# Queries placed in two halves, recurrence inputs in two banks, rows in two loads, a bias added by TensorE

**Trace summary.** One profiled execution on the slowest core, in us unless ns is written; L12 is line 12 of the kernel. 1 busy time (PEld: TensorE's weight loads), 2 busy tenths in 40 slices (PEclk: granted clock), 3 DMA queues, 4 the chain that ended last, 5 costly groups with the idle time before them and its releaser, 6 DMA issues.

```text
span 195.7 us, 5297 instructions; the slowest of 8 cores (194.1 to 195.7 us)
## 1 busy us (share of the span) xinstructions
PE 172.9 (88%) x1887; PEld 121.9 (62%) x1887; DVE 146.7 (75%) x646; ACT 142.0 (73%) x512; POOL 17.0 (9%) x44
## 2 busy tenths in 40 slices
PE   7989689878998979999999987799799999979981
PEld 3566466466776757677666765467479767646750
DVE  0389698789997998889879978979370589569732
ACT  3169987169999998998999933499459779339840
POOL 8100011100111011000000132201100000100011
PEclk9999999999999999999999999999999999999998
DMA  6899999999700000000000000000000000000000
GB/s 103 201 252 292 288 201 357 365 342 352 290 10 5 0 2 3 0 3 0 3 3 3 0 3 0 2 3 0 0 2 3 0 3 0 5 0 0 3 0 25
DMA packets 3486, 15.29 MB, mean 78 GB/s; under 512 B 640, under 2 KB 2176, under 8 KB 2560
## 3 DMA queue, kind: packets, MB, share of 16 engines
q1 hardware_dynamic: 3456, 14.90, 25.2%
HBM read 14.83 MB, written 0.07 MB: 76 GB/s over the span
## 4 chain that ended last, share of the span: by engine, by line
PE 46%; ACT 20%; DVE 12%; DMA 9%; issue 7%; SPq 2%; POOL 1%; POOLq 0%; DVEq 0%
ACT probs L1347 14%; PE turned L1036 12%; DMA rows<-in_rows 9%; PE scores L1001 9%; PE mixed L1056 7%; PE chain_ps L1079 6%; ACT probs_t L1359 4%; DVE probs L1444 3%; PE scores L1079 3%; SPq L869 2%; PE scores L1230 2%; PE scores L953 2%; PE turned L1232 2%; DVE probs_t L1456 1%; POOL rstd L927 1%
## 5 line engine op out<-in xcount | busy, mean ns | idle before, releaser
L1347 ACT ACTIVATE probs<-probs,minus_max 128x256 f32<-128x256 f32 (+1 forms) x176 | 85.4, 489 | 17.4 <-DVE minus_max L1444 17.2
L1036 PE MATMUL turned<-ident_in,probs 128*128 128x128 f32 x336 | 48.7, 280 | 2.6 <-ACT probs L1347 1.7
L1036 PEld LDWEIGHTS turned<-ident_in,probs 128*128 128x128 f32 x336 | 36.5, 141 | 12.2 <-issue 4.8
L1347 ACT ACTIVATION_READ_ACCUMULATOR probs<-probs,minus_max 128x1 f32 x176 | 33.5, 191 | 0.0
L1359 ACT ACTIVATE probs_t<-turned 128x512 f32<-128x512 f32 (+1 forms) x50 | 27.9, 573 | 3.2 <-PE turned L1036 3.2
L1444 DVE CUSTOM_DVE_ANT_0 probs<-scores,bias 128x256 f32<-128x256 f32 x64 | 23.4, 419 | 2.9 <-PE scores L1001 2.7
L927 POOL TENSOR_TENSOR rstd<-moments,minus_half 128x1 f32<-128x1 f32 x21 | 11.5, 548 | 157.3 <-DVE moments L1475 157.3
L1456 DVE COPY probs_t<-turned 128x512 f32<-128x512 f32 (+1 forms) x38 | 24.2, 649 | 1.1 <-PE turned L1036 1.1
L937 PE MATMUL turned<-filler 128*128 128x384 bf16 x82 | 20.4, 358 | 1.2 <-POOL filler L901 1.2
L1444 DVE CUSTOM_DVE_ANT_0 probs<-scores,zeros 128x256 f32<-128x256 f32 x48 | 17.7, 417 | 0.9 <-PE scores L1016 0.5
L1444 DVE DVE_READ_ACCUMULATOR2_ANT minus_max<- 128x1 f32 x176 | 14.5, 82 | 0.0
(11 more groups left out here) (236 smaller groups left out, 267.0 us busy)
## 6 DMA issues: line engine op xcount, KB each, us to landing
bias<-in_bias SPq DMA_DIRECT2D x4, 2048.0 KB, 28.8
w_l<-in_w_l SPq DMA_DIRECT2D x2, 1024.0 KB, 16.2
rows<-in_rows SPq DMA_DIRECT2D x1, 1728.0 KB, 17.1
rows<-in_rows SPq DMA_DIRECT2D x1, 448.0 KB, 7.1
w_l<-in_w_l SPq DMA_DIRECT2D x1, 384.0 KB, 16.6
w_l<-in_early SPq DMA_DIRECT2D x1, 320.0 KB, 7.1
w_l<-in_early SPq DMA_DIRECT2D x1, 192.0 KB, 3.8
w<-in_w SPq DMA_DIRECT2D x1, 192.0 KB, 18.1
```

What stands on the lines that cost most here:

```text
L1036: last = pe.transpose(turned[:, half, q * S + c * P:q * S + (c + 1) * P], probs[gi % 2][:, 2 * half + q, c * P:(c + 1) * P], ident[:, :])
L1347: last = act.activation(out, out, ACT.Exp, bias=minus_max_of(a, s, m, slice(pos, pos + 1)), scale=-1.0, accum_out=sums[s][:, head(a, m, po ...
```

**Old kernel.**

| what | value |
|---|---|
| time, median of 3 runs (lowest to highest) | 197.91 us (197.77 to 198.36) |
| the profiled execution: its own time / span of its slowest core | 197.49 us / 195.7 us |
| spans of the cores | 194.1 to 195.7 us |
| PE / DVE / ACT / POOL busy | 172.9 / 146.7 / 142.0 / 17.0 us |
| chain that ended last, by engine | PE 46%, ACT 20%, DVE 12%, DMA 9%, issue 7% |

**Computes.**

```python
# L0: self-attention and cross-attention, 16 heads of width 8, then an MLP; three layer norms
z = _mha(x, x, Wq1, Wk1, Wv1, mask0, causal=True);      x1 = _layernorm(x + z, ...)
z = _mha(x1, context, Wq2, Wk2, Wv2, mask1, causal=False); x2 = _layernorm(x1 + z, ...)
...
# L1: the same, with biased projections; a wide feed-forward with two relus
q = (q_in @ wq + bq).reshape(b, ql, H, HD)...
ff = relu(relu(out @ ff_w1 + ff_b1) @ ff_w2 + ff_b2)
out = _layernorm(ff + out, ff_g, ff_b)
# L2: cross-attention with 8 heads of width 16, then a recurrence over the tokens
U = (xn @ W_in.T + b_in) @ Bmat
s = silu(s @ A.T) + u_t          # for each of 256 tokens
x = residual + states @ Cmat + mod
# L3: self-attention, cross-attention (16 heads), feed-forward with gelu
```

**Patch.** It does four things, and writes new order strings for the engines.

1. In layers 0 and 1 (16 heads, `blocks == 4`) the queries are placed by two instructions of two copies each; the scores of the first two groups wait for the first, those from the third group on for the second. Layer 3 did this before.
2. The two steps `l2_u`, which make the recurrence's inputs, write to PSUM banks 2 and 3 instead of both to bank 4, and TensorE's order at the end of the phase sets `l2_u` of lane 0 ahead of `l2_in` of lane 1.
3. The second load of rows is split: the 11 rows of layer 1 (704 KB) stay where they were, the 16 rows of layers 2 and 3 are loaded behind the layer-2 weights. Each use waits for its own part.
4. In layer 1's feed-forward the bias `l1_ff2b` is added by TensorE, as a product of the identity with the bias row into the same bank ahead of `ff2`; VectorE then needs one instruction instead of two dependent ones.

```diff
+L1_ROWS = 18
...
-SEEDED = {"out_projection l1s", "out_projection l2a", "out_projection l3s", "out_projection l3c", "ff2 l3c"}
+SEEDED = {"ff2 l1s", "out_projection l1s", "out_projection l2a", "out_projection l3s", "out_projection l3c", "ff2 l3c"}
...
 FIRST_BANKS = {"target": (LANES_BANK, 3), "project k l3s 0": (0, 0), "project k l3s 1": (1, 1), "project q l3s": (2, 2),
-               "project v l3s": (LANES_BANK, LANES_BANK)}
+               "project v l3s": (LANES_BANK, LANES_BANK), "l2_u": (2, 3)}
...
-        bank = LANES_BANK if name == "l2_u" else self.bank(name, lane)
+        bank = self.bank(name, lane)
...
-COPIES1 = "BBDAAABAABADAAAACADABCDDCCDDDDCAACBA"
+COPIES1 = "BBDAAABAABADAAAAAACCBCBCACDDDDCADCBA"
-COPIES3 = "DCBCBCBC"
+COPIES3 = "CCBCBCBC"
 TENSOR_ORDER1 = (
-    "1001011s01t0s0tv0vts0tv0v0t10st0v0tv1tv1v010011010s01tstv1tvst0v0v0ts0t0v01v1010ts1t0vv01ts10t11vvt1"
-    "1ts01vvtst1vva0t0st1va1vtstva1tstvavts0tvvt0vt1vv10000111100s1t1s0tvvt0t1vv1001101")
+    "1001011s01ts0t0vv0ts0vt0v0t10st0v0t1vtv1v010011010s0ts1t1vtvst0v0v0ts0t00v1v1010ts1t0vv10ts10t11vvt1"
+    "1ts0v1vtst1vva0tst0vv1at1st1vatstvvats0tvvt0vt1vv10000111100s1t1s0tvvt0t1vv1001011")
...
-            load("rows", rows[:, L0_ROWS:, :], t["rows"][L0_ROWS * P:].partition_broadcast(P))
+            load("rows1", rows[:, L0_ROWS:L1_ROWS, :], t["rows"][L0_ROWS * P:L1_ROWS * P].partition_broadcast(P))
             load("l2", w_sb["l2"][:, :], t["w_l2"])
+            load("rows", rows[:, L1_ROWS:, :], t["rows"][L1_ROWS * P:].partition_broadcast(P))
...
-                placed = plan.done.get((f"project q {a.name}", 1 if a is L3S else 0)) if a.layer == "l3" else None
+                placed = plan.done.get((f"project q {a.name}", s if ph == 1 else 1 if a is L3S else 0)) if a.blocks == 4 else None
                 if m == 0:
                     operands = plan.operands(n, 0, of_lengths=False)
                     if placed is not None:
-                        operands[placed.lane] = placed.after
-                        pe.wait_ge(sig["half_placed"], 1 + (a is L3C))
+                        if operands[placed.lane] == placed.k:
+                            others = [plan.done[o].k for o in operand_steps(a, s)[0]
+                                      if o[1] == placed.lane and plan.done[o].k < placed.k]
+                            operands[placed.lane] = max([placed.after] + others)
+                            pe.wait_ge(sig[f"half_placed{placed.lane}"], placed.half)
...
                 if seeded:
-                    if st.name != "out_projection l3s":
-                        pe.wait_ge(sig[f"residual_ready{st.lane}"], RESIDUALS[st.name])
-                    product(0, P, ident, tok["R"][:, s, :], stop=False)
+                    if st.name == "ff2 l1s":
+                        need("rows1")
+                        residual = row("l1_ff2b")
+                    else:
+                        if st.name != "out_projection l3s":
+                            pe.wait_ge(sig[f"residual_ready{st.lane}"], RESIDUALS[st.name])
+                        residual = tok["R"][:, s, :]
+                    product(0, P, ident, residual, stop=False)
                     steps_done({st.lane: st.after})
...
-                if a.layer == "l3":
+                if a.blocks == 4:
+                    if a.biased_qkv:
+                        need("cols")
                     for first in (0, 2):
                         part = slice(first, first + 2)
-                        last = dve.tensor_tensor(out[:, part, :], product[:, part, :], scales[:, part, :], ALU.mult)
+                        if a.biased_qkv:
+                            last = dve.scalar_tensor_tensor(out[:, part, :], product[:, part, :], qk_bias(a, "q"),
+                                                            scales[:, part, :], op0=ALU.add, op1=ALU.mult)
+                        else:
+                            last = dve.tensor_tensor(out[:, part, :], product[:, part, :], scales[:, part, :], ALU.mult)
                         if first == 0:
-                            last.then_inc(sig["half_placed"], 1)
+                            last.then_inc(sig[f"half_placed{st.lane}"], 1)
...
                     if a.biased_qkv:
-                        need("rows")
+                        need("rows1" if a.layer == "l1" else "rows")
                         last = dve.tensor_tensor(out, src, row(a.bv).rearrange("p (h d) -> p h d", h=a.heads), ALU.add)
...
                 elif w == "ff2":
                     if a is L1S:
-                        read_early(dve.tensor_tensor(Z, product, row("l1_ff2b"), ALU.add), st)
-                        link(dve.scalar_tensor_tensor(Z, Z, 0.0, X2, op0=ALU.max, op1=ALU.add))
+                        read_early(dve.scalar_tensor_tensor(Z, product, 0.0, X2, op0=ALU.max, op1=ALU.add), st)
```

More of the change, by code:

```diff
@@ L226, in __init__ @@
         self.of_q = self.what == "project" and self.args[0] == "q"
+        if self.of_q and self.a.blocks == 4:
+            count["half"] += 1
+        self.half = count["half"]
         self.of_k = self.what == "project" and self.args[0] == "k"
@@ L373, in __init__ @@
         self.order = []
-        self.counts = [{"step": 0, "product": 0, "norm": 0, "early": 0} for _ in range(TILES)]
+        self.counts = [{"step": 0, "product": 0, "norm": 0, "early": 0, "half": 0} for _ in range(TILES)]
         self.done = {}
@@ L654 @@
 SCALAR_ORDER1 = (
-    "1001eeeeeee0ee0eeeeekee0eKeke0eee1keeKeee00keKeeee1kK100011eeeeeekKe1eeeeeeeeekKk0ee0eeeekeeK00ek0ee"
-    "K11ee100eeeKk1ekK0eeeeeKee11eekK1eeeeek11eKk0eeeeeeee1eKeeeeeeekek1eeeeeKeeeeeeKekeeeeeekeeekee0eeek"
-    "eeeeeKkK10000011111000eeee111eeeeKk0eeKeeeeeekK1000111")
+    "1001eeeeeeee0ee0eeeeeek0ekKee0eee1ekKeeek00eeKeeee1kK100011eeeeeeekeKe1eeeeeeekKk0ee0eeeeekKe00ek0ee"
+    "K11ee100eeeKk1ekK0eeeeeKek11eeek1eKeeee11eKK0eeeeeeee1eKeeeeeeeeKeee1ekeKeeeeeeKeekeeeeekeeekee0eeek"
@@ L658 @@
+    "eeeeeKkK10000011111000eeee111eeeek0eeKeeeeeekK1000111")
 VECTOR_ORDER1 = (
-    "0101mm0mmm1mmmKkmmmkKmmmmm00K1mmm0mmmmm000mmm0mmmm0kmK01001101010101mmm0mmmmm0mmmkmmKmm1m10mmmKmmm0m"
-    "m010mmmmmmm0m0101mmmmmmmm101k1mmm0mmmm1m1K10mmmmmmm0mkKmmkmm1mmm0mK10mmmmKmmmm1k1mmmmmkmmmKmmmmmKmmm"
-    "0K1mmmmm0mKmmk0101011100001011mm1mmmmmm10mmmkmmmm0mkK10011101")
+    "0101mm0mmmmmm1KkmmmkKmmmmm100Kmmm0mmmmm000mm0mmmmmm0kK01001110100101mmmm0mmmm0mmmmkmKm1mm10mmmKmmm0m"
+    "m010mmmmmmm0m0101mmmmmmmm1101mmm0mmmm1m1k1k0mmmmmm0mmkKmmkmm1mmmm0kK1mmk0mmmmmm11mmmmkmmmm1KmmmmmmKm"
@@ L662 @@
+    "m0Kmmmmm0Kmmmk0101011100001011mmmm1mmmm1K0mmmkmmmmmk0K10011101")
 TENSOR_ORDER3 = (
-    "01010ss1tss0t1vt1vt0vv01100ss1ststvtvt0vv0000000")
+    "01010s1sst0stv1tv1t0vv01100ss1ststvtvt0vv0000000")
 SCALAR_ORDER3 = (
-    "00eeeekeeeeeeeeKeeee1K0100eeeeeeeeeeeeKeeeeK00000000")
+    "00eeeeeeeeKeeeKeeeee1K0100eeeeeeeeeeeeKeeeeK00000000")
 VECTOR_ORDER3 = (
-    "011mmmmmmmmK1mmm0mkmm1mmkK0k00010mmmmmm1mmkmmmKmkmmmmkK0k00000")
+    "011mmmmmmm1mmmkmm0kmmmm1kK0k00010mmmmmmmm1kmmmKmkmmmmkK0k00000")
@@ L668 @@
 FILLERS1 = (
-    "0050016000310000000000000003000000001000000000000000242000100300000000000000000000000000000000000000"
+    "0050016000210000000000000003000000001000000000000000242000003000000000000000000000000000000000000000"
     "0000000000000000000000000000000000000000000000000000000000000000000000000000000001000000020026000200"
-    "0000000000010041152")
+    "0000000000010041142")
 FILLERS3 = (
@@ L788, in build @@
         loaded = {k: sem(f"loaded_{k}") for k in ("x", "ident", "l0", "l0_rest", "cols", "consts", "context", "rows0", "masks", "masks3",
-                                                  "rows", "l1", "l2", "l3", "bias10", "bias11", "bias00", "bias01")}
+                                                  "rows1", "rows", "l1", "l2", "l3", "bias10", "bias11", "bias00", "bias01")}
         consts_made = sem("consts_made")
@@ L799, in build @@
                 "product_read", "scores_ready", "max_ready", "probs_ready", "turned_ready", "kept0", "kept1", "mixed_ready",
-                "half_placed", "residual_ready0", "residual_ready1")}
+                "half_placed0", "half_placed1", "residual_ready0", "residual_ready1")}
         vector_link = sem("vector_link")
@@ L810, in build, with rows_of_layer @@
         step_z, step_h, step_state = sem("step_z"), sem("step_h"), sem("step_state")
+        def rows_of_layer(name):
+            return {"l0": "rows0", "l1": "rows1"}.get(name[:2], "rows")
         def row(name):
@@ L917, in _ @@
             pool.wait_ge(consts_made, CONSTS_MADE)
-            pool.wait_ge(loaded["rows"], 16)
+            pool.wait_ge(loaded["rows1"], 16)
             pool.tensor_tensor(row("l1_bo2"), row("l1_bo2"), row("l1_b1"), ALU.add).then_inc(side_bias_ready, 1)
@@ L1187, in build @@
         LOADS = {"x": 16, "ident": 16, "l0": 16, "l0_rest": 16, "cols": 16, "consts": 2 * 16, "context": 16, "rows0": 16,
```

(14 more changed lines are left out.)

**Outcome.** Faster: a run takes 1.0% less time than it did.

The changed kernel took 195.95 us (median of 5 runs, 195.63 to 196.43), the kernel before on the same chip 198.36 us (197.77 to 198.45): ratio 0.9897, 95% interval 0.9871 to 0.9924, which is 2.04 us of 198.36. The ratios in this document are those on record and not quotients of the two medians (here the medians differ by 2.41 us). The time was forecast at 195.3 us from 197.91.

A forecast was written before the change was run, and what follows sets the result against it. No single engine was taken to bound the kernel, but a chain 46% TensorE, 20% ScalarE, 12% VectorE. Terms 1.5 + 0.7 + 0.25 + 0.3 = 2.75 us, lowered to 2.6 for engines close behind, gave 195.3 us, range 193.8 to 196.7.

The forecast's parts named there:

- the entry to the recurrence: Start of the recurrence: separate banks and lane 0's l2_u product first let lane 1's start 1.56 us sooner; counted 1.5 us.
- the queries in halves: Query placements in layers 0 and 1: first half ready sooner, perhaps two of eight placements on the chain; counted 0.3 us.
- The load of rows in two parts: First use of layer 1's rows: a smaller load removes VectorE's 0.95 us wait on the chain; counted 0.7 us.
- The bias on TensorE: Layer 1's feed-forward: one dependent VectorE instruction less per lane against two more TensorE passes; counted 0.25 us.
- The new orders: The engines' new order strings: taken as neutral, with no gain or loss counted.
- the three small terms: Split load of rows 0.7 us, bias on TensorE 0.25 us and halved queries 0.3 us.

**Why the prediction was right on the total and wrong in three of its terms.**

**The main cause** of the measured gain is the entry to the recurrence. With the two PSUM banks and TensorE's order for the last products put alone into the old kernel, it went from 197.14 to 195.55 us (ratio 0.9924, interval 0.9906 to 0.9943), and the stretch from layer 2's first scores to the recurrence's first silu from 20.98 to 19.32 us. In the kernel before, the products that make the recurrence's inputs for the two lanes went into one bank: lane 1's could start only when VectorE had read lane 0's out of it. The prediction worked out 1.56 us from that wait and counted 1.5; it measured 1.66. Its account was right that both parts work together: the banks alone, put into the old kernel, gave 1.16 us of it, the order on top of them the other 0.5. What it did not see is that the shared bank held up lane 0's product too, behind ScalarE's reading of the step ahead of lane 1's (l2_in): lane 0's product started 1.04 us after that step's matmuls, and 0.49 us after them with a bank of its own.

**The step that failed: the queries in halves.** The prediction said that the first half takes 0.42 us where all took 0.68 to 0.75, and that two of eight placements stand on the chain, a gain of 0.3 us. Placing the queries whole again in the changed kernel made the way to layer 2's first scores 0.43 us shorter (111.99 instead of 112.42). So the halves cost 0.43 us: 0.20 ahead of layer 0's cross-attention, 0.18 from there to layer 1's, 0.05 after. At the three places where scores follow within about 1 us of a placement, the placed product lay in a bank of `scores`, which the scores overwrite, and the wait for that bank ends with the second half. The 0.42 us of the prediction came from layer 3's cross-attention, where the product lies in another bank, and there the scores do start 0.48 us after the placement began, right behind the first half. What stays is the price of the second instruction: two halves take 0.75 us where one took 0.68, and 0.88 where one took 0.75. Both facts stood in the trace of the kernel before, in the operand names (`queries<-scores`) and in the durations. The Trainium skill, page "PSUM — Partial Sum Buffer", section "PSUM bank collisions raise a hardware error", says to guard PSUM by bank and quadrant and not by address. By that rule a half that is ready elsewhere does not free the bank. The trace fits it, as in layer 1 scores started 1.02 us after the placement's start where the first half took 0.48; but here the scores also overwrite the very columns in which the product lies, so the wait would be needed by address too, and no run separates the two.

Durations of the placements in the changed kernel, in ns min/median/max, then first and last start in us:

```profile
L1551 DVE TENSOR_TENSOR queries<-chain_ps,ident_in x8: 411/414/425, 8.5 to 171.4; 128x256 f32<-128x256 f32 x8
...
L1548 DVE SCALAR_TENSOR_TENSOR queries<-scores,cols,ident_in x4: 475/480/484, 62.3 to 77.4; 128x256 f32<-128x256 f32 x4
```

Half the elements take 414 ns instead of 680 and 480 instead of 746: both save 266 ns, so, if the time grows evenly with the length, 148 and 214 ns of an instruction do not depend on it. The Trainium skill, page "VectorE: DVE Perf Modes", section "The TRN2 errata — SBUF-src ops pay a fixed extra latency per instruction", gives (N + 151)/0.96 ns for a float32 tensor_tensor; as an estimate for 256 and 512 elements that is 424 and 691 ns, and the traces have 414 and 680, within 3%.

**The load of rows in two parts: 0.7 us expected, about nothing in the time.** The prediction took the wait of 0.95 us at the first use of layer 1's rows for a cost of every execution. It was real and went, but it was that of the slowest core of one execution. Of the eight cores two waited (1.04 and 0.30 us behind the rest at the first normalised output), six did not. The slowest core was still 0.83 us behind at the output (182.33 us from its first scores, against 181.50), but the next slowest core's span was only 0.5 us shorter (195.2 against 195.7), so even there no more than that could be won. Splitting the load alone left no core waiting and changed the time by a ratio of 0.9999 (interval 0.9981 to 1.0018). The failed step is taking the profiled core for all: the prediction looked at one core, where the rows of another would have shown no wait.

**The bias on TensorE: 0.25 us expected, 0.18 measured** (9.81 us from layer 1's last output to layer 2's first scores, 9.99 with the bias back on VectorE). The extra product was meant to run ahead, but for one lane its bank still held the feed-forward's first product, so it started only when ScalarE had read that. TensorE in the changed kernel:

```profile
119.96 0.49 PE L1090 MATMUL chain_ps<-rows,ident_in 128*128 128x128 f32 x2 [0.46 <-ACT hidden L1405]
120.29 1.06 PE L1090 MATMUL chain_ps<-w_l,hidden 128*128 128x128 f32 x8
```

The 8 products of `hidden` follow 0.33 us later. Counted from the start of ScalarE's reading, they start 1.01 us later in the changed kernel and 0.77 with the bias back on VectorE, which costs 0.24 us; VectorE has one instruction of 0.29 us less. So here too the wait for a bank still in use took part of the gain.

**The new orders: taken as neutral, 0.19 us lost in layer 3.** With the old strings of layer 3 the stretch from the first target copy to the cross-attention's first scores took 19.21 us as before, with the new ones 19.40. The prediction put the orders at nothing without a reason. Up to layer 1's last output the rest of the change gained 0.09 us (102.16 with queries placed whole, 102.25 before).

**The sum.** On a core that does not wait for rows, 1.66 + 0.18 - 0.43 - 0.19 = 1.22 us (1.31 with the 0.09), and the two traces differ by 1.28 (181.50 to 180.22). The times say 2.04 us (ratio 0.9897, interval 0.9871 to 0.9924) and, timed again, 1.66 (0.9916, interval 0.9893 to 0.9940). The prediction's 2.6 us and 195.3 were too far by what the halves, the rows and the orders did not give: it counted 1.25 us for the three small terms together, and they came to -0.44 with the orders. That the total still came close rests on the one large term, and in part on luck: the times gained more than the traces explain.

Why the times show 0.4 to 0.8 us more than the traces of undisturbed cores is open. Part of it can be noise: 1.28 us is a ratio of 0.9935, inside the interval of the second measurement, but outside that of the first. The kernel before itself took 197.14 and 197.10 us in two series, and 198.36 and 197.96 in those in which the changed kernel was timed. In the last of these the median span of its cores over all executions was 195.15 us, against 194.8 and 194.9 in the first two, so it was longer there on most cores and not on its slowest alone. Late rows in the kernel before are a candidate, but the split alone, with at most 0.37 us by its interval, was not shown to bring it.

**What to carry to other kernels.**

A consumer can start on the first half of a result only if it needs nothing else that the second half holds, and the PSUM bank from which it is copied is such a thing: look at which bank the consumer writes before splitting the producer. Where two short chains meet at a barrier, give each step its own bank and issue the lane that is ready first; here that gave 1.66 us, and in the traces the kernel with that part alone was 0.40 us faster than the one with all four and the new orders (179.82 against 180.22 us from the first scores to the output). A wait for a load that one core shows should be looked up on the other cores before it is counted.

**What the runs showed of the hardware.**

On a core without a late load the same kernel repeats within 0.3 us over 180 us: six cores of the kernel before took 181.47 to 181.64 us from the first scores to the output, and the changed kernel took 180.22 in one execution and 180.21 in another on core 0. The times of whole executions of that kernel spread over 195.63 to 196.66. Single stages repeat more closely: from layer 2's first scores to the first silu the kernel before took 20.98 to 21.01 us on its eight cores, the changed kernel 19.32 to 19.34. Differences of 0.2 us are thus read from stages of the trace, where the time of an execution cannot tell them.
